# Column loads of the first sixteen tiles left out, small transfers moved ahead of large ones, and the beginning's lists reordered

### Which function is being tuned?

```python
xB = einsum('bsh,nh->bsn', x, B); xD = einsum('bsh,oh->bso', x, D)
state = state @ A.T + xb_t                      # for every step of a sequence
out = einsum('bsn,hn->bsh', states, C) + xD
out = layernorm(out) * gamma + beta
x = layernorm(x + out)
# fp4_linear: xq, wq = q(x), q(w), with q = blockwise E2M1 in blocks of 16, scale = max|block|/6
h = silu(fp4_linear(x, w_gate)) * fp4_linear(x, w_up)      # 704 wide
x = layernorm(x + fp4_linear(h, w_down))
```

### Which lines change?

- VECTOR_COPIES names the groups of xT that VectorE copies back: eleven in place of two.
- Tiles 0 to 15 have no transfer to xtTile: t_hi and t_lo read xT itself, once the group with the tile's columns has been copied back.
- SyncE's list: the transfers that fill tMat now stand ahead of the last weights, cStack ahead of x's pieces 4 and 5, qPad ahead of 6 and 7; the first rows of x follow, gamma and beta come last. The load of a tile is split into three operations; those of rows of tiles 4 to 7 stand ahead of the states of tiles 0 to 7.
- The written-out beginnings of the four engines' lists are in another order, and TensorE has five single warming matmuls (`busy(1)`) among its powers. The loop's lists are the same, but for SyncE's.

```diff
@@ -90,12 +90,12 @@
     LINKS = ROUNDS + 4
     GROUPS = 4 * HALVES
 
-    VECTOR_COPIES = (0, 28)
+    VECTOR_COPIES = (0, 2, 7, 9, 14, 15, 17, 19, 23, 25, 28)
 
 
     POWER_COPIES = [3 + 2 * (e >= 0) + sum(1 + (k == LOG_C) + (k <= LOG_C + LOG_S) for k in range(1, e + 1))
                     for e in range(-1, SQUARES)]
-    FILLED = dict(pe=7, act=8, dve=6, pool=8)
+    FILLED = dict(pe=7, act=8, dve=6, pool=8, sp=8)
 
     RING = 4
 
@@ -309,6 +309,16 @@
             return ((wdLo if low else wdHi)[:, first:first + KDA, k * P:(k + 1) * P],
                     src[:, 0:KDA * P].rearrange("p (c k) -> p c k", k=P))
 
+        def is_early(h, m):
+            return isinstance(h, int) and h * CHUNK + m < PEELED * CHUNK
+        def tile_columns(h, m):
+            if is_early(h, m):
+                return xT[:, h, m, :, :]
+            return xtTile[:, m % RING, :, :]
         def x_columns(u):
 
             t = 2 * (u % 4)
@@ -357,63 +367,58 @@
             sp.dma_start(wg[part:P, full, :], w_up[0:P - part, :]).then_inc(s_wload[1], 16)
             load_x(2)
             load_x(3)
-            sp.dma_start(wg[:, full + 1:WG_ROWS, :],
-                         w_up[P - part:FF, :].rearrange("(r p) k -> p r k", p=P)).then_inc(s_wload[2], 16)
-            sp.dma_start(wX[:, WG_ROWS * H:].rearrange("p (r k) -> p r k", k=FF),
-                         w_down.rearrange("(r p) k -> p r k", p=P)).then_inc(s_wload[3], 16)
-            for h in range(4, HALVES):
-                load_x(h)
-            sp.dma_start(gamma_b[:, :], gamma.unsqueeze(0).to_broadcast([P, H])).then_inc(s_bcast, 16)
-            sp.dma_start(beta_b[:, :], beta.unsqueeze(0).to_broadcast([P, H])).then_inc(s_bcast, 16)
             sp.wait_ge(s_tDiag, 1)
             sp.wait_ge(s_pwc, POWER_COPIES[LOG_C + 1])
             for i in range(2, CHUNK, 2):
                 sp.dma_start(tMat[N * i:N * i + N, 0:N * i],
                              qRev[:, CHUNK - i:CHUNK, :].rearrange("p a n -> p (a n)")).then_inc(s_tMat, 16)
+            sp.dma_start(wg[:, full + 1:WG_ROWS, :],
+                         w_up[P - part:FF, :].rearrange("(r p) k -> p r k", p=P)).then_inc(s_wload[2], 16)
+            sp.dma_start(wX[:, WG_ROWS * H:].rearrange("p (r k) -> p r k", k=FF),
+                         w_down.rearrange("(r p) k -> p r k", p=P)).then_inc(s_wload[3], 16)
             sp.wait_ge(s_dDone, 2)
             sp.wait_ge(s_pad, 1)
             for q, part_ in enumerate((cHi, cLo, cHi)):
                 sp.dma_start(as_f32(cStack[N * q:N * q + N, :]), as_f32(part_)).then_inc(s_cstack, 16)
+            load_x(4)
+            load_x(5)
             sp.wait_ge(s_qpad0, 1)
             for c in range(SUPER):
                 r = SUPER - 1 - c
                 sp.dma_start(qPad[N * r:N * r + N, c // 4, c % 4, :],
                              qRev[:, 0:CHUNK, :].rearrange("p a n -> p (a n)")).then_inc(s_qpad, 16)
+            load_x(6)
+            load_x(7)
+            for tile in range(RING):
+                sp.dma_start(xTile[:, tile, :], x_v[0, :, tile, :]).then_inc(s_ldx[tile], 16)
+            sp.dma_start(gamma_b[:, :], gamma.unsqueeze(0).to_broadcast([P, H])).then_inc(s_bcast, 16)
+            sp.dma_start(beta_b[:, :], beta.unsqueeze(0).to_broadcast([P, H])).then_inc(s_bcast, 16)
 
             def load_columns(h, m):
                 j, r = m % CHUNK, m % RING
+                if isinstance(h, int) and h * CHUNK + m < PEELED * CHUNK:
+                    return
+                sp.wait_ge(s_y, done(h, m - RING))
                 sp.dma_start(xtTile[:, r, :, :], xT[:, h + m // CHUNK, j, :, :]).then_inc(s_ldt[r], 16)
 
-            def load_states(h, m, parts=(0, 1, 2)):
+            def load_states(h, m):
                 j, r = m % CHUNK, m % RING
+                tile = h * CHUNK + m
                 cols = bass.ds((h + m // CHUNK) * P, P)
                 rows = slice(N * (CHUNK - 1 - j), N * (CHUNK - j))
-                for q in parts:
-                    part_ = (statesHi, statesHi, statesLo)[q]
-                    sp.dma_start(as_f32(stTile[N * q:N * q + N, r, :]), as_f32(part_[rows, cols])).then_inc(s_ld[r], 16)
-            copied(sp, 3)
-            for tile in range(RING):
-                load_columns(0, tile)
-            for tile in range(RING):
-                sp.dma_start(xTile[:, tile, :], x_v[0, :, tile, :]).then_inc(s_ldx[tile], 16)
-            sp.wait_ge(s_sthi, 1)
-            load_states(0, 0, (0, 1))
-            sp.wait_ge(s_states, 1)
-            load_states(0, 0, (2,))
-            for tile in range(1, RING):
-                load_states(0, tile)
-            def load(h, m):
-                j, r = m % CHUNK, m % RING
-                tile = h * CHUNK + m
-                sp.wait_ge(s_y, done(h, m - RING))
-                sp.wait_ge(s_xb, done(h, m - RING))
-                load_columns(h, m)
+                if not isinstance(tile, int) or tile >= RING:
+                    sp.wait_ge(s_y, done(h, m - RING))
                 if isinstance(tile, int) and tile == PEELED * CHUNK - 1:
                     sp.wait_ge(s_states, PAIRS)
-                load_states(h, m)
+                for q, part_ in enumerate((statesHi, statesHi, statesLo)):
+                    if isinstance(tile, int) and tile == 0 and q % 2 == 0:
+                        sp.wait_ge(s_states if q else s_sthi, 1)
+                    sp.dma_start(as_f32(stTile[N * q:N * q + N, r, :]), as_f32(part_[rows, cols])).then_inc(s_ld[r], 16)
+            def load_tile(h, m):
+                j, r = m % CHUNK, m % RING
+                sp.wait_ge(s_xb, done(h, m - RING))
                 sp.dma_start(xTile[:, r, :], x_v[h + m // CHUNK, :, j, :]).then_inc(s_ldx[r], 16)
 
             def store(h, m):
@@ -421,7 +426,19 @@
                 sp.wait_ge(s_out, done(h, m))
                 sp.dma_start(out_v[h + m // CHUNK, :, j, :], outTile[:, r, :]).then_inc(s_st[r], 16)
 
-            run(sp, [(load, 0), (store, 12)], RING)
+            load_tile(0, 4)
+            load_tile(0, 5)
+            load_tile(0, 6)
+            load_tile(0, 7)
+            load_states(0, 0)
+            load_states(0, 1)
+            load_states(0, 2)
+            load_states(0, 3)
+            load_states(0, 4)
+            load_states(0, 5)
+            load_states(0, 6)
+            load_states(0, 7)
+            run(sp, [(load_columns, 0), (load_states, 0), (load_tile, 0), (store, 12)], FILLED["sp"])
             for r in range(RING):
                 sp.wait_ge(s_st[r], 16 * TILES // RING)
 
@@ -490,7 +507,7 @@
 
             def t_lo(h, m):
                 pool.wait_ge(s_thi, done(h, m))
-                nc.gpsimd.tensor_tensor(tLo[:, m % 2, :, :], xtTile[:, m % RING, :, :], as_f32(tHi[:, m % 2, :, :]),
+                nc.gpsimd.tensor_tensor(tLo[:, m % 2, :, :], tile_columns(h, m), as_f32(tHi[:, m % 2, :, :]),
                                         ALU.subtract).then_inc(s_tlo, 1)
...
@@ -521,63 +538,63 @@
             pow1 = rstd(ve1t, rs1, s_ve1, s_pow1)
             pow2 = rstd(ve2t, rs2, s_ve2, s_pow2)
             pow3 = rstd(ve3t, rs3, s_ve3, s_pow3)
+            t_lo(0, 0)
+            t_lo(0, 1)
             w_norm(0)
             w_norm(1)
-            t_lo(0, 0)
-            t_lo(0, 1)
             w_scale(0)
+            w_norm(2)
             w_scale(1)
-            w_norm(2)
+            w_scale(2)
             w_norm(3)
             w_norm(4)
-            w_scale(2)
-            w_scale(3)
-            w_norm(5)
             add_beta(0, 0)
             add_beta(0, 1)
+            w_norm(5)
             add_beta(0, 2)
             add_beta(0, 3)
+            w_scale(3)
             w_scale(4)
             w_scale(5)
             pow1(0, 0)
             t_lo(0, 2)
-            pool.wait_ge(s_pow1, 1)
-            pool.wait_ge(s_tlo, 3)
-            w_twice()
             add_beta(0, 4)
             pow2(0, 0)
+            pow1(0, 1)
             t_lo(0, 3)
-            pow1(0, 1)
...
@@ -682,11 +699,13 @@
                 nc.scalar.activation(xm[:, m % 2, :], xq[:, m % 2, :], ACT.Abs, scale=MAGIC).then_inc(s_mx, 1)
 
             def t_hi(h, m):
-                r = m % RING
                 if isinstance(h, int) and 2 <= h * CHUNK + m < FILLED["act"]:
                     act.wait_ge(s_y, done(h, m - 2))
-                act.wait_ge(s_ldt[r], done_dma(h, m))
-                nc.scalar.copy(tHi[:, m % 2, :, :], xtTile[:, r, :, :]).then_inc(s_thi, 1)
+                if is_early(h, m):
+                    copied(act, 4 * h + m // 2)
+                else:
+                    act.wait_ge(s_ldt[m % RING], done_dma(h - PEELED, m))
+                nc.scalar.copy(tHi[:, m % 2, :, :], tile_columns(h, m)).then_inc(s_thi, 1)
 
             def x_hi(h, m):
                 act.wait_ge(s_tx, done(h, m))
@@ -747,131 +766,122 @@
             powers(1)
             powers(2)
             powers(3)
+            g_copy()
+            xt_copy(1)
             powers(4)
-            xt_copy(1)
```

(311 more changed lines are left out.)

### What does the profiler show before the change?

How to read it: one execution, slowest core, us unless ns; L and a number is a source line. 1 busy time by engine, 2 the same in 40 slices (tenths; PEclk the granted TensorE clock), 3 DMA queues, 4 the chain that set the end, 5 groups by cost and what they waited for, 6 DMA issues and landing times.

```text
span 598.3 us, 12712 instructions
## 1 busy us (share of the span) xinstructions
PE 556.8 (93%) x3665; PEld 495.7 (83%) x3665; DVE 513.0 (86%) x1228; ACT 472.4 (79%) x1422; POOL 493.2 (82%) x672
## 2 busy tenths in 40 slices
PE   7449949999999999999999999999999999999974
PEld 6346637799999999999999999999999999999863
DVE  5138536999999999999999999999999999999971
ACT  3245546688888888998888888888888888888753
POOL 2037346799999999999999999999999999998642
PEclk7757868999999999999999999999999999999996
DMA  8950011111111112111111111111111111100000
GB/s 292 408 123 2 7 50 49 39 41 47 57 58 58 58 48 60 54 56 55 51 53 56 56 56 56 56 56 56 56 56 56 56 56 55 53 21 18 19 27 35
DMA packets 38075, 38.33 MB, mean 64 GB/s; under 512 B 7008, under 2 KB 36768, under 8 KB 37024
## 3 DMA queue, kind: packets, MB, share of 16 engines
q1 hardware_dynamic: 38048, 38.00, 20.1%
HBM read 19.50 MB, written 8.39 MB: 47 GB/s over the span
## 4 chain that ended last, share of the span: by engine, by line
PE 80%; DVE 6%; SPq 6%; POOL 2%; DMA 2%; issue 2%; ACT 2%; POOLq 0%; DVEq 0%; ACTq 0%
PE gu L1331 39%; PE turned L1331 18%; PE yb L1331 7%; PE turned L1397 7%; PE turned L1357 2%; DMA xtTile<-xT 2%; SPq L394 1%; SPq L336 1%; PE yb L1345 1%; PE turned L1408 1%; PE turned L1407 1%; SPq L381 1%; DVE scratch L1026 1%; DVE scratch L1050 1%; DVE htLo L1055 1%
## 5 line engine op out<-in xcount | busy, mean ns | idle before, releaser
L1331 PE MATMUL gu<-wguHi,xtHi 128*128 128x512 f32 (+1 forms) x384 | 151.6, 395 | 1.4 <-DVE xtLo L1019 1.3
L1331 PE MATMUL gu<-wguLo,xtHi 128*128 128x512 f32 (+1 forms) x384 | 144.3, 376 | 0.0
L1331 PE MATMUL gu<-wguHi,xtLo 128*128 128x512 f32 (+1 forms) x384 | 144.3, 376 | 0.0
L1331 PE MATMUL turned<-wdHi,htHi 128*128 128x256 f32 x320 | 92.1, 288 | 3.8 <-DVE htLo L1055 3.8
L508 POOL TENSOR_TENSOR scratch<-scratch 128x704 f32<-128x704 f32 x64 | 92.1, 1440 | 2.9 <-DVE scratch L1040 2.2
L513 POOL TENSOR_TENSOR scratch<-scratch 128x640 f32<-128x640 f32 x64 | 82.0, 1281 | 12.1 <-DVE scratch L1050 12.1
L1331 PE MATMUL turned<-wdHi,htLo 128*128 128x256 f32 x320 | 91.6, 286 | 0.0
L1331 PE MATMUL turned<-wdLo,htHi 128*128 128x256 f32 x320 | 90.7, 283 | 0.0
L1331 PEld LDWEIGHTS gu<-wguHi,xtLo 128*128 128x128 f32 x384 | 72.5, 189 | 12.3
L1331 PEld LDWEIGHTS gu<-wguHi,xtHi 128*128 128x128 f32 x384 | 72.5, 189 | 11.1 <-DVE xtLo L1019 2.3
L1331 PEld LDWEIGHTS gu<-wguLo,xtHi 128*128 128x128 f32 x384 | 72.7, 189 | 8.2
(11 more groups left out here) (194 smaller groups left out, 1622.2 us busy)
## 6 DMA issues: line engine op xcount, KB each, us to landing
xT<-in_L_attn_x_dram SPq DMA_DIRECT2D x8, 1024.0 KB, 13.4
xtTile<-xT SPq DMA_DIRECT2D x64, 128.0 KB, 2.1
scratch<-in_L_attn_x_dram SPq DMA_DIRECT2D x64, 128.0 KB, 2.4
out_dram<-scratch SPq DMA_DIRECT2D x64, 128.0 KB, 1.9
stTile<-statesHi SPq DMA_DIRECT2D x128, 8.0 KB, 1.7
stTile<-statesLo SPq DMA_DIRECT2D x64, 8.0 KB, 1.7
scratch<-in_L_ffn_w_down_dram SPq DMA_DIRECT2D x1, 704.0 KB, 14.1
scratch<-in_L_ffn_w_up_dram SPq DMA_DIRECT2D x1, 640.0 KB, 12.8
```

The costliest lines, as they stand in the source:

```text
L1331: ins = nc.tensor.matmul(to, l, r, start=(first and q == 0), stop=(last and q == len(passes) - 1))
```

### What were the times without the change?

| | |
|---|---|
| median of 3 runs | 596.43 us (595.5 to 598.21) |
| profiled execution | 600.9 us, span 598.3 us |
| TensorE matmul busy | 556.8 us (93%) |
| VectorE busy | 513.0 us (86%) |
| GpSimd busy | 493.2 us (82%) |
| ScalarE busy | 472.4 us (79%) |
| mean granted TensorE clock | 0.947 |

### What happened to the run time?

Change in run time: -3.4%.

| | before | after |
|---|---|---|
| median | 597.32 us (595.5 to 600.17, 4 runs) | 577.13 us (574.02 to 579.65, 4 runs) |
| ratio, 95% interval | | 0.9655 [0.9592, 0.9719] |
| profiled execution, span | 600.9 us, 598.3 us | 574.02 us, 572.2 us |
| mean granted TensorE clock, profiled | 0.947 | 0.979 |

The change takes 20.2 us off the median. The two profiled executions lie further apart, 26.9 us: the profiled execution of before (600.9 us) was slower than all four behind its median, and that of after the fastest of its four. Sizes are therefore taken from the medians, and places from the traces.

What follows compares the result with a forecast made beforehand. The prediction took TensorE to bound from about 110 us and the order of the lists before that. It summed 15.7 + 4 - 1, say 18.5 us less, to 578 us, range 569 to 589 us.

Steps and rivals of the forecast that it cites:

- Bound and place: Whole kernel: TensorE bounds from about 110 us, unchanged; before that the order of the lists bounds, and there the change acts.
- The steady part: From about 110 us: TensorE never pauses, busy 120.00 of 120.00 us from 180 us at clock 1.00; work left alone.
- Reading tHi from xT: Between 20 and 40 us: the wait at the first tHi loses its cause; nearly all of TensorE's 15.7 us gained.
- The first copy: At the first tHi: ScalarE stands 17.0 us because the 128 KB copy from xT is queued behind megabytes of x.
- The small transfers ahead: From 20 to 30 us, DMA queues full at 419 GB/s: they make x's last pieces arrive a little later.
- the first hole: Between 20 and 40 us: TensorE waits 15.7 us and GpSimd 20.3 us behind ScalarE's 17.0 us at the first tHi.
- The second wait: Where the tiles start: GpSimd and TensorE wait up to 4.8 us over late rows of x; issued earlier, 4 us gained.
- Clock and new waits: In the beginning: clock better without the idle stretch, against small waits of the new order; together 1 us lost.
- The way to the other side: Tile 0's states stand behind row loads waiting for add_beta and the weights' chain; if late, every tile starts late: 602 us.

### Why was the prediction right, and which step of it missed?

The prediction was 578 us; the kernel takes 577.13. The main cause of the outcome is that TensorE is no longer stopped and slowed in the beginning by inputs that were small and ready, but stood behind megabytes in SyncE's list and queue. With only the columns of tiles 0 to 15 taken from xT and SyncE's new order of issues, every other list left as it was, the kernel takes 576.07 us of 597.71, all of the gain. The gain was 20.2 us and not the 18.5 of the forecast; that the time is met within 0.9 us is in part luck, as the median of before came out at 597.32 us and not at the 596.43 that the forecast started from.

**Bound and place: right.** The steady part was said to be left alone, and is: TensorE is busy for 120.00 of 120 us in it before and after, and from tile 0's last products to the end it is 484.9 and 484.3 us.

**Reading tHi from xT was said to give back nearly the whole 15.7 us that TensorE waited, since what follows in the lists "can start at once": this step failed.** With that alone the kernel took 589.28 us, 8.4 us less. What followed could not all start. tMat, a matrix of 12 KB in three transfers that the product behind the wait reads, stood behind the same megabytes and landed at 34.4 us, hidden until then by the longer wait; TensorE now waited 3.8 us for it and then worked until 53.5 us at a granted clock of 0.50. With tMat's three transfers moved ahead as well the time was 581.14 us. So the 15.7 us do come out (15.8 us less than the 596.9 us of before on that chip), but of two edits. That the two figures are so near is chance in part: the wait was taken one for one, and nothing was put down for the slow stretch that a wait leaves behind.

**The first copy was said to be late because it is queued behind the megabytes of x: half of the cause.** Of ScalarE's 17.0 us, 7.3 had passed before SyncE issued the copy, at 26.94 us, as it was still issuing the transfers ahead of it in its list; 9.7 us went from the issue to the landing.

**The small transfers ahead were seen only as a cost, by which x's last pieces come later.** They are half of the gain from the first hole, and x's last pieces are waited for nowhere in the trace of after. The landing times of tMat (15 to 16 us for 2 to 6 KB) were in the trace before and would have shown it: issued at 17.1 us and landed some 16 us later, tMat cannot be ready at 31 us, where the pulled-in list needs it.

**The second wait, GpSimd's for the rows of tile 4, was put at 4 us: right in mechanism.** With the rows of tiles 4 to 7 put back behind the states, GpSimd waits 3.5 us again and the kernel takes 579.86 us, 2.7 us more than with them ahead. From the kernel with the columns and tMat alone (581.14 us) to the one with all of SyncE's new order (576.07 us) it is 5.1 us, and up to 56.34 us TensorE's products with cStack stand at the same moments in both. The prediction read two details wrongly: the rows of tile 4 stood behind sixteen transfers and not thirteen (twelve of the states of tiles 0 to 3, four of tile 4, issued from 67.64 to 77.77 us), and the sum that TensorE waited for was that of the second tile.

**Clock and new waits, 1 us lost together: mis-sized.** With 15.7 and 4 us taken as forecast, the 20.2 us leave about 0.5 us gained for both, and what a wait costs through the clock is several us. With tMat as late as before but TensorE kept busy by 16 idle matmuls through the wait, the time fell from 589.28 to 583.42 us (4.4 us by the ratios to the kernel before on each chip) although the product behind the wait started at the same moment. Over the 14 us behind the wait the clock was 0.88, and 0.50 where the wait was left idle. The Trainium skill ("TensorE: Matmul & The Clock Gate", What's actually happening) says that a block sets the clock between 1.2 and 2.4 GHz by how busy TensorE has been recently. The traces agree for the fall, which came behind the 3.8 us of idling and did not come there once they were filled; the return came late, for TensorE was busy for 18.39 of the next 19 us at 0.50 all the same.

**The way to the other side** was that the states of tile 0 would be held up behind row loads, for which 602 us were given without a working. They were not: the last row load was issued by 41.15 us, the first states at 44.99 us when they were ready.

What each part of the beginning's gain is, by medians: columns 8.4 us, tMat ahead 8.1 us, the rest of SyncE's order (rows ahead among it) 5.1 us, 21.6 us together (the kernel with tMat ahead ran on another chip than its two neighbours, where the kernel before took 596.9 and not 597.71 us); the engines' lists nothing that can be measured. The parts hold in this order only: SyncE's order alone, without the columns, brought 6.9 us, because ScalarE's wait for the first copy stayed at 14.8 us.

That a small transfer waits behind large ones of its queue is also what the Trainium skill leads one to expect: "DMA: Bandwidth & Descriptors", Queues, rings and completion order, has SyncE own one row of rings, whose descriptors each DMA engine consumes in ring order. The traces agree: tMat's landing took 15.5 us with 5.6 MB issued just ahead of it (four pieces of x, the last weights, gamma and beta), and 7.6 us issued ahead of them.

Open: why executions of the same kernel before spread over 595 to 601 us, at mean clocks of 0.964 to 0.947. The profiled one took 600.9 us, and that of after was the fastest of its four, which is why the traces show 26 us of gain and not 20.

### What carries over to other kernels?

When a wait is taken away, list every input of the work that it let through, with issue and landing time, and compare each with the moment at which it will now be needed: a wait of 17 us hid a second one that ended 2 us before it. Count the time that the issuing engine needs for its list as well: 7.3 of the 17 us had passed before the copy was issued. Issue the few KB that many operations need ahead of the megabytes that are wanted last. A wait of TensorE in front of dense work costs more than its length; where it can't be removed, idle matmuls into a free bank through the wait can be worth it (4.4 us by the ratios for sixteen of them here, 5.9 by the medians).

### What did the runs show of the hardware that was not expected?

- With the columns alone, after one idle stretch of 3.8 us the granted clock stayed at 0.50 for all of the 19 us that followed, though TensorE was busy for 18.39 of them. With the idle stretch filled the first tile starts 6.6 us earlier (55.02 and 61.66 us); with the wait gone as well it starts another 2.8 us earlier (52.27 us). The slow stretch cost more than the wait.
- Three transfers of 2, 4 and 6 KB took 15.2 to 16.2 us from issue to landing behind 5.6 MB of the same queue, and 7.3 to 8.0 us with the last weights and four megabytes of x behind them.
- SyncE's own issues vary in length, and no row names the cause: in the run with the columns alone it took 6.90 us to issue the last four pieces of x, at 8.96 us, where the same four issues took 2.73 us at 13.07 us in the run with tMat ahead.
